# Time mixing of the next batch laid between the products of this batch's cross attention, with the weights streamed

**Trace summary.** How to read it: one execution, slowest core, us unless ns; L and a number is a source line. 1 busy time by engine, 2 the same in 40 slices (tenths; PEclk the granted TensorE clock), 3 DMA queues, 4 the chain that set the end, 5 groups by cost and what they waited for, 6 DMA issues and landing times.

```text
span 2595.0 us, 36266 instructions
## 1 busy us (share of the span) xinstructions
PE 2412.8 (93%) x11788; PEld 1776.1 (68%) x11789; DVE 1024.5 (39%) x3065; ACT 581.4 (22%) x1794; POOL 378.1 (15%) x537
## 2 busy tenths in 40 slices
PE   5999999999999999989998999899999999499998
PEld 3777767776867676867776777677776777355554
DVE  1354345333543354344444344345443533222222
ACT  2113211231123122312131213211231222011111
POOL 0220032002200220022001310031002200011111
PEclk8889988998799889988898889987998899699999
DMA  8000000000000000000000000000000020633333
GB/s 301 10 9 9 9 17 9 9 10 17 1 17 1 26 1 17 1 26 1 17 1 9 17 17 1 10 17 1 17 9 17 1 104 9 246 65 61 60 65 61
DMA packets 28029, 84.00 MB, mean 32 GB/s; under 512 B 5533, under 2 KB 6173, under 8 KB 25854
## 3 DMA queue, kind: packets, MB, share of 16 engines
q1 hardware_dynamic: 18830, 51.78, 5.9%
q0 software_dynamic: 8320, 18.94, 3.8%
q10 hardware_dynamic: 720, 11.14, 1.0%
HBM read 56.34 MB, written 25.51 MB: 32 GB/s over the span
## 4 chain that ended last, share of the span: by engine, by line
PE 84%; DVE 4%; issue 4%; POOL 3%; ACT 2%; DMA 1%; SPq 0%; POOLq 0%; DVEq 0%; ACTq 0%
PE ps L406 37%; PE ps L632 8%; PE ps L548 7%; PE ps L609 4%; PE ps L600 4%; PE ps L610 4%; PE ps L466 2%; PE ps L535 2%; PE ps L618 2%; PE ps L520 2%; POOL space L1327 2%; PE ps L521 1%; PE ps L536 1%; PE ps L538 1%; PE ps L611 1%
## 5 line engine op out<-in xcount | busy, mean ns | idle before, releaser
L406 PE MATMUL ps<-space 128*128 128x256 f32 (+7 forms) x4720 | 1125.8, 379 | 35.8 <-ACT space L836 7.4
L406 PEld LDWEIGHTS ps<-space 128*128 128x128 f32 (+2 forms) x4720 | 773.9, 199 | 287.2 <-issue 141.4
L632 PE MATMUL ps<-space 128*128 128x512 f32 x512 | 260.7, 593 | 0.0
L1003 DVE COPY_PREDICATED space<-space,ps 128x256 f32<-128x256 uint8 x384 | 170.1, 443 | 203.2 <-PE ps L548 161.5
L548 PE MATMUL ps<-space 64*128 64x128 f32 x1536 | 240.5, 326 | 0.0
L1073 DVE TENSOR_REDUCE space<-ps 128x1 f32<-128x256 f32 x256 | 108.8, 425 | 323.5 <-PE ps L611 323.5
L548 PEld LDWEIGHTS ps<-space 64*128 64x128 f32 x1536 | 234.0, 239 | 0.0
L1292 POOL TENSOR_SCALAR space<-space 128x1 f32<-128x1 f32 (+1 forms) x80 | 16.1, 201 | 1414.7 <-DVE space L935 1084.6
L836 ACT COPY space<-ps 128x256 f32<-128x256 f32 x256 | 95.4, 372 | 441.0 <-PE ps L618 441.0
L1067 DVE TENSOR_TENSOR space<-ps,space 128x256 f32<-128x256 f32 x256 | 108.7, 425 | 214.8 <-PE ps L600 214.8
L609 PEld LDWEIGHTS ps<-space 128*128 128x128 f32 x512 | 94.7, 190 | 132.3 <-DVE space L1067 78.4
(11 more groups left out here) (165 smaller groups left out, 2382.3 us busy)
## 6 DMA issues: line engine op xcount, KB each, us to landing
space<-in_w_experts ACTq DMA_DIRECT2D x5, 2176.0 KB, 18.8
space<-routed_tokens SPq DMA_DIRECT2D x42, 258.0 KB, 2.6
space<-in_w_experts SPq DMA_DIRECT2D x3, 2176.0 KB, 13.5
space<-in_xo SPq DMA_DIRECT2D x2, 2048.0 KB, 15.7
space<-in_x SPq DMA_DIRECT2D x8, 512.0 KB, 3.2
space<-in_ctxT SPq DMA_DIRECT2D x8, 512.0 KB, 3.3
out_x<-space SPq DMA_DIRECT2D x8, 512.0 KB, 2.8
routed_tokens<-space SPq DMA_DIRECT2D x9, 258.0 KB, 2.8
```

The costliest lines, as they stand in the source:

```text
L406: last = mm(dst, a, b, start=(n == 0), stop=(n == len(pairs) - 1))
L632: mm(ps[:, 7, :], o_head[u % 2], wvo[:, h, :], start=(h == 0), stop=(h == XH - 1)).then_inc(s["out_mm"], 1)
L1003: nc.vector.copy_predicated(a, pick[:, n, :], ps[:, 2 + n // 2, (n % 2) * T:(n % 2 + 1) * T]).then_inc(s["near_picked" if n % 2 else "leve ...
```

**Old kernel.**

- median of 3 runs: 2576.25 us (2557.68 to 2617.43)
- profiled execution, own time: 2596.81 us
- its span: 2595.0 us
- mean granted TensorE clock: 0.904
- busy: TensorE: 2412.8 us, 93%
- busy: VectorE, ScalarE, GpSimd: 1024.5, 581.4, 378.1 us
- memory traffic: 84.00 MB, 32 GB/s over the span

**Reference program.**

```python
x = x + time_mix(layernorm(x))        # linear attention with data-dependent decay, 8 heads of 64
x = x + cross(layernorm(x), ctx)      # 16 heads of 128 over 256 keys, low-rank queries and keys
x = x + moe(layernorm(x))             # 8 experts of width 352, best 2 of each token

# time_mix: five mixed inputs, each h + xx * (maa_f + z_f @ w2_f), z = tanh((h + xx*maa_x) @ w1)
r, k, v, g = xr @ W_r.T, xk @ W_k.T, xv @ W_v.T, silu(xg @ W_g.T)
w = exp(-exp(tanh(xw @ dw1) @ dw2 + time_decay))
out_t = r_t @ (u * k_t v_t + S);  S = k_t v_t + w_t * S       # over t, for each head
return (groupnorm(out) * gamma + beta) * g @ W_o.T

# cross: scores masked to keys within 8 before the token's segment id
scores = where(good, (q_nope @ k_nope.T + q_rope @ k_rope.T) * scale, -1e30)
return softmax(scores) @ v @ W_o
```

**Patch.** Cross attention of batch i and time mixing of batch i + 1 become one stage of 32 slots. In each slot every engine's list holds the unit of cross attention and, between its parts, up to three pieces of time mixing (`front_a`, `front_b`, `front_c`), written out per slot. PSUM banks 0 to 3 belong to time mixing, 4 to 7 to cross attention, where query, scores, and probabilities together with values now have one bank each. The mask is added by VectorE in the instruction that takes the row maximum, no longer by a product with the identity. Three buffers take the five projection matrices in turn, loaded anew for each batch; x is loaded twice. Raw values are copied out of PSUM before the group norm. The loop holds two batches (buffers of cross attention alternate), the first time mixing and the last cross attention stand alone, and six experts instead of three are loaded ahead of the expert stage.

The diff, cut to its core (TensorE and the parts of VectorE and the loads that matter):

```diff
-EARLY = 3
+EARLY = 6
+HEADS_FROM = 13
...
-        wr, wk, wv, wg, wo = (tiles(KT * C, KT) for _ in range(5))
+        stream = [tiles(KT * C, KT) for _ in range(3)]
+        wk = wg = stream[0]
+        wv = wo = stream[1]
+        wr = stream[2]
...
+            def front_loads(n, m, r=None):
...
+                sp.wait_ge(s["k_mm"], n * 2 + 2)
+                load(wg.rearrange(flat), "wg", "stream_in_0")
+                sp.wait_ge(s["v_mm"], n * 2 + 2)
+                load(wo.rearrange(flat), "wo", "stream_in_1")
+                if more:
+                    sp.wait_ge(s["r_mm"], n * 2 + 2)
+                    load(wr.rearrange(flat), "wr", "stream_in_2")
+                    sp.wait_ge(s["g_mm"], n * 2 + 2)
+                    load(wk.rearrange(flat), "wk", "stream_in_0")
+                    sp.wait_ge(s["x1_transposed"], (n + 1) * HALF)
+                    load_tokens(n + 1)
+                    sp.wait_ge(s["wo_mm"], (n + 1) * HALF)
+                    load(wv.rearrange(flat), "wv", "stream_in_1")
...
+            def gram_near(n, h, b):
+                k, p = divmod(h, 2)
+                rows, at = slice(HS * p, HS * (p + 1)), (HS * p, 0)
+                q = lev[(k + 1) % 2]
+                if b == 0 and h >= 1:
+                    pe.wait_ge(s["near_picked"], n * (3 * RH) + 3 * h)
+                elif b == 1:
+                    pe.wait_ge(s["far_copied"], n * RH + h + 1)
+                elif b == 2:
+                    pe.wait_ge(s["near_picked"], n * (3 * RH) + 3 * h + 1)
...
+            def head_piece(n, j):
+                h, q = divmod(j, 5)
+                if q == 0 and h + 2 < 8:
+                    after(pe, "o_raw", n * RH + h - 1 if h >= 2 else 0)
+                    gaps(n, h + 2)
+                elif q == 1:
+                    gram_far(n, h)
+                elif q >= 2:
+                    gram_near(n, h, q - 2)
+                    if q == 3 and h >= 1:
+                        values(n, h - 1)
...
+            def front_a(n, r, m, u):
...
+                elif HEADS_FROM <= u and 3 * (u - HEADS_FROM) < 5 * RH:
+                    head_piece(n, 3 * (u - HEADS_FROM))
...
-            def scores(i, u):
-                t = u // XH
+            def scores(i, u, p):
+                if u == 0:
+                    pe.wait_ge(s["kr_ready"], i + 1)
                 pe.wait_ge(s["head_ready"], i * UNITS + u + 1)
-                if u >= 2:
-                    after(pe, "exp_done", i * UNITS + u - 1)
-                q, dst = q_head[u % 2], ps[:, 2 + u % 2, 0:T]
-                mm(dst, q[:, 0, :], kvcT, start=True, stop=False)
-                mm(dst, q[:, 1, :], krT, start=False, stop=False)
-                mm(dst, ident_bf[:], bias[:, t, :], start=False, stop=True).then_inc(s["score_mm"], 1)
+                after(pe, "max_ready", i * UNITS + u)
+                q, dst = q_head[u % 2], ps[:, 5, 0:T]
+                mm(dst, q[:, 0, :], kvcT[p], start=True, stop=False)
+                mm(dst, q[:, 1, :], krT[p], start=False, stop=True).then_inc(s["score_mm"], 1)
...
+            def slots(i, p, n, r, last_batch=False):
+                for u in range(UNITS):
+                    if i is not None:
+                        scores(i, u, p)
+                    front_a(n, r, 1 - p, u)
+                    if i is not None and u >= 1:
                         prob_transpose(i, u - 1)
+                    elif r is not None and u == 0:
+                        prob_transpose(r, UNITS - 1)
+                    if i is not None and u + 1 < UNITS:
+                        head_query(i, u + 1, p)
+                    front_b(n, r, 1 - p, u)
+                    if i is not None and u >= 1:
+                        weigh(i, u - 1, p)
+                    elif r is not None and u == 0:
+                        weigh(r, UNITS - 1, 1 - p)
+                    front_c(n, r, 1 - p, u)
+                    if i is not None and u >= 1:
+                        head_output(i, u - 1)
+                    elif r is not None and u == 0:
+                        head_output(r, UNITS - 1)
+                if n is not None:
+                    head_query(n, 0, 1 - p)
+
+            slots(None, 1, 0, None)
+            slots(0, 0, 1, None)
+            with pe.Fori(0, (B - 2) // 2) as pair:
+                for odd in range(2):
+                    slots(pair * 2 + (1 + odd), 1 - odd, pair * 2 + (2 + odd), pair * 2 + odd)
+            slots(B - 1, 1, None, B - 2)
...
+            def row_max(i, u, p):
+                after(dve, "prob_transposed", i * UNITS + u - 1)
+                after(dve, "exp_done", i * UNITS + u - 3)
+                wait_apart(dve, "score_mm", i * UNITS + u + 1)
+                nc.vector.tensor_tensor_reduce(
+                    out=prob[u % 2], in0=ps[:, 5, 0:T], in1=bias[p][:, u // XH, :], scale=-1.0, scalar=BIG,
+                    op0=ALU.add, op1=ALU.min, accum_out=negmax[:, u % 4:u % 4 + 1]).then_inc(s["max_ready"], 1)
...
+            def head_piece(n, j):
+                h, q = divmod(j, 5)
+                k, p = divmod(h, 2)
+                if q >= 2:
+                    pick_near(n, h, q - 2)
+                if q == 2 and p == 1 and k + 1 < KT:
+                    decay_queries(n, k + 1)
+                if q == 2 and p == 1 and k >= 1:
+                    group_norm(n, k - 1)
+                if q == 4 and p == 0 and k >= 1:
+                    group_stats(n, k - 1)
...
+            def slots(i, p, n, r):
+                for u in range(UNITS):
+                    if i is not None:
+                        row_max(i, u, p)
+                    if i is not None and u == XH + 1:
+                        add_cross(i, 0, p)
+                    front_a(n, r, 1 - p, u)
+                    if i is not None and u + 1 < UNITS:
                         head_query(i, u + 1)
+                    if i is not None:
+                        divide(i, u)
+                    front_c(n, r, 1 - p, u)
```

More of the change, by code:

```diff
@@ L347, in _ @@
[L347 to L355, removed]
+                sp.dma_start(rows.rearrange("(h p) c -> p h c", p=P), xres[p]).then_inc(s["x2_stored"], 16)
@@ L422, in _ @@
             pe.wait_ge(s["ones_set"], 3)
[L423 to L431, removed]
+            pe.wait_ge(s["pick_set"], 1)
+            pe.wait_ge(s["cross_in"], 16 * 7)
+            pe.wait_ge(s["gap_in"], 16)
+            pe.wait_ge(s["router_in"], 16 * 7)
@@ new lines, in output_transposes, with output @@
+            def output_transposes(n, k):
+                pe.wait_ge(s["o_normed"], n * KT + k + 1)
+                for t in range(HALF):
+                    c = (k % 2) * T + t * P
+                    last = nc.tensor.transpose(ps[:, k // 2, c:c + P], o_tok[:, t, k * P:(k + 1) * P], ident)
+                last.then_inc(s["o_transposed"], 1)
+            def output(n, t):
+                for k in range(KT):
+                    pe.wait_ge(s["o_gated"], n * KT + k + 1)
+                    last = mm(ps[:, 2 + t, :], oT[:, k, t * P:(t + 1) * P], wo[:, k, :], start=(k == 0), stop=(k == KT - 1))
+                last.then_inc(s["wo_mm"], 1)
@@ new lines, in route_logits, with route_ranks @@
+            def route_logits(r):
+                pe.wait_ge(s["x3T_ready"], (r + 1) * HALF)
+                for h in range(HALF):
+                    last = accumulate(ps[:, 0, h * E:(h + 1) * E], [(x3T[:, k, h * P:(h + 1) * P], router[:, k, :]) for k in range(KT)])
+                last.then_inc(s["logit_mm"], 1)
+            def route_ranks(r):
+                pe.wait_ge(s["both_ready"], r + 1)
+                b = both[:].rearrange("p h e -> p (h e)")
+                mm(ps[:, 2, 0:HALF * E], before[:, 0, :], b, start=True, stop=True)
+                mm(ps[:, 2, HALF * E:2 * HALF * E], before[:, 1, :], b, start=True, stop=True).then_inc(s["rank_mm"], 1)
@@ new lines, in front_b @@
+            def front_b(n, r, m, u):
+                if u == 4 and r is not None and n is not None:
+                    route_logits(r)
+                if n is None:
+                    return
+                if u == 0:
+                    latent_rows(n)
+                elif u == 1:
+                    hidden_transposes(n)
+                elif u == 5:
+                    decay_low_rank(n)
+                elif u == 6:
+                    pe.wait_ge(s["mix_used"], n * MIX + 2)
+                    mix(2, 0)
+                elif u == 8:
+                    pe.wait_ge(s["k_ready"], n * 2 + 2)
+                    project_rows(wv, mixed_x[0], 1, 2, "v_mm")
+                elif u == 11:
+                    pe.wait_ge(s["mixed_ready"], n * MIX + 5)
+                    pe.wait_ge(s["stream_in_0"], n * 32 + 32)
+                    pe.wait_ge(s["r_ready"], n * 2 + 1)
+                    project(wg, mixed_x[0], 0, 3, "g_mm")
+                elif u == 12:
+                    pe.wait_ge(s["r_ready"], n * 2 + 2)
+                    project(wg, mixed_x[0], 1, 2, "g_mm")
```

(196 more changed lines are left out.)

1035 lines of the change are left out of this document (507 added, 528 removed).

**Predicted.** TensorE was taken to bound the kernel where the change acts. Clock, filled idle time and mask, less new waits, made a batch 22 us shorter, 154 us over 7; 2576 less some 160 gave 2415 us, between 2310 and 2530.

**Effect.** The kernel now needs 1.4% less time.

The changed kernel takes 2544.33 us (2532.70 to 2547.93), the kernel before 2581.12 us in the same comparison: a ratio of 0.986, with an interval of 0.982 to 0.991. It is faster, by 1.4%, where 6% was forecast. The profiled execution took 2532.70 us, its span is 2530.9 us.

What follows compares the result with a forecast made beforehand.

Steps and rivals of the forecast that it cites:

- run alone and keep their times: First time mixing and last cross attention, outside the interleaved batches: their times were to stay unchanged.
- The clock: Time mixing products placed between cross attention's, where the clock is full: 0.10 of a 257 us batch given back, 26 us.
- The mask: Product adding the mask in each cross attention head, 0.11 us, goes to VectorE: 3 us of a batch.
- The new waits: Single banks and fixed engine order delay the row maximum in interleaved slots: 0.5 us for each of 32, 16 us.
- old ones filled: TensorE's idle 9 us in a batch were to be mostly filled by interleaving.
- VectorE's picks and decayed queries: In interleaved slots, picks (443 ns, 384 of them) and decayed queries (417 ns) delay the row maximum the next head awaits.
- The length of a batch: A loop batch, taken as 257 us before, was to take about 235 us: 22 us less for each of 7.
- The sum: Whole kernel: 154 us from 7 batches, some 160 us in all, off 2576 us, giving 2415 us.
- the routing and the experts: Expert stage: six experts instead of three in place before it, worth a few us.

**Why the prediction was wrong.**

The forecast was 2415 us, with a range from 2310 to 2530; measured were 2544 us. The direction was right.

- **The main cause of the small gain.** Laying the time mixing between the products of cross attention gave back most of what was forecast from the clock, but the change also reordered each unit of cross attention, and that was paid where the unit stands alone: the last cross attention went from 110 to 162 us, the largest single loss against the forecast. With the order of before restored there, and the output product again one unit later in all slots, the kernel takes 2490 us, 4.0% under the kernel before, and that stage 113 us.
- **The step that failed: the first time mixing and the last cross attention "run alone and keep their times".** For the last cross attention, standing alone is what made it slow. A unit went from 3.39 to 4.73 us, because ScalarE took the next unit's exponential ahead of the copy that TensorE was waiting for, and because the output product no longer lay a unit behind the product with the values. With only the output product put back a unit took 4.11 us, with only the copy put back 3.90, with both 3.3, although each stage of the unit still had a single PSUM bank. Between pieces of time mixing such trips are partly covered (TensorE idled 3.8 us in all for that copy in the 7 batches, 18.4 us in the last cross attention); in the last batch nothing covers them. 32 units of 1.34 us are 43 of the 52 us, and 5 went to the clock. The forecast saw the two lists and did not compare the order within a unit.
- **The first time mixing** did not keep its time either. It ended 19 us later: TensorE began it 5 us later (53 instead of 48 us), behind the load of the context, and it took 13 us more, of which about 7 went to the clock. That part is loose in any case: the same instructions, in two kernels that differ only behind it, ended at 215 and 236 us in one execution each, with 34 and 60 us lost to the clock.
- **The clock.** Forecast: 26 us of a batch given back, 182 us of 7. Shown: 130 to 166 us, from 161 or 198 us lost to 31 or 32, as a wait at half clock is counted whole as a wait or half as lost to the clock. The step held in kind and for the greater part in size, and with the stages run apart in the changed kernel the clock of the time mixing fell back to 0.79 and the kernel took 3083 us.
- **The mask.** Forecast 3 us of a batch; its 32 products of 0.109 us are 3.5 us, and they are gone. Held.
- **The new waits.** Forecast: 16 us of new waits and 9 of old ones filled, 7 us net in a batch. Measured: from 219 to 284 us in 7 batches, 9 us net (4 us, from 256 to 286, by the other count). The size was about right and the cause wrong. VectorE's picks and decayed queries were to delay the row maximum; in the trace VectorE idles 707 us before row maxima, and the picks hold TensorE directly for 8 us in the 7 batches. The largest new wait was for ScalarE: 56 us before the output product, where there had been 1. Next to it stand the products of 64 rows, which TensorE now enters 224 times and not 56: 107 us are lost before, among and behind them, where there had been 59 (68 by the other count). The forecast had no term for either. Taking 41 of the 56 us away, by the output product one unit later, gave only 15 us of the 7 batches back, as other waits and the clock took the rest. Which of those waits could be packed further was not tried.
- **The length of a batch.** The forecast took a stretch of 257 us for a batch of the loop. From scores to scores a batch took 271 us on average, so that 252 us after, 17 above the forecast 235, are still 18 us less over the 7, where 22 were forecast: 128 us of 154.
- **The sum.** Forecast 160 us less; shown in the traces 128 + 7 - 52 - 19 = 64 us, and 37 us between the medians. The 7 us are the routing and the experts, where a few were forecast. Of the 96 us that the traces fall short, 52 are the last cross attention, 19 the first time mixing and 26 the batches.

The Trainium skill, "Perfetto Trace Analysis", section "Identifying the Most-Contended Engine", warns that the busy share of matmuls does not tell how near TensorE is to its peak. The traces agree: busy for 95% of the 7 batches before and 96% after, while 417 us before and 316 us after went to the clock and to waits.

**What to carry to other kernels.**

When two stages are interleaved, look at the places where one of them is left alone, at the ends of the loop: an order within a stage that its partner covers is bare there, and can be written differently there. Before pricing, set the old and the new order of each engine's list side by side, unit by unit: every producer and consumer that came closer together is a round trip, here 0.6 and 0.8 us of a lone unit. And measure a batch from one mark to the same mark of the next, not by a round stretch.

**What was not expected of the hardware.**

The granted clock of the same instructions differed between kernels: ahead of the first scores, in kernels with the same first time mixing, 34 us were lost to it in the changed kernel and in the one with only the output product later, 44 us with the stages run apart, and 60 us in each of the three that copy the probabilities first, everywhere or in the last batch only. Each is one execution, and why the clock fell is not known; but a difference of 20 us between single executions has to be read with that in mind. While small products, most of them of 64 rows, ran one after the other in the kernel before, the clock stood at its lower level, 0.50, though TensorE counted as fully busy (10.00 of the 10 us from 690 us on). In all it stood there for 150 of the 317 us that products of 64 rows took in the 7 batches, and also for 221 of the 1278 us of products of 128 rows. Interleaved, none of the 281 us of products of 64 rows was at the lower level, and the clock of the 7 batches was 0.98.

A change from products of 96 or 128 rows to such of 64 rows cost some 0.1 us: in the interleaved stage the products of 96 rows on L788 begin at 905.97 us and, at 0.11 us each, the four instructions take 0.44 us, but the first of 64 rows begins at 906.51 us. The 224 changes into such products lost 21 us in the 7 batches, and the 224 out of them as much again.
